# First batch of a two-layer graph network: degrees by groups of four row tiles, with units of two chunks in between

### What does this kernel compute?

```python
# B, N, D, H = 8, 2048, 256, 1024
d_inv_sqrt = (jnp.sum(adj, axis=-1) + 1e-05) ** (-0.5)
adj_norm = d_inv_sqrt[..., :, None] * adj * d_inv_sqrt[..., None, :]
support = jnp.einsum('bni,io->bno', x, w0)
x = layernorm(x + jnp.einsum('bnm,bmo->bno', adj_norm, support) + bias0)
agg = epsilon * x + jnp.einsum('bnm,bmd->bnd', adj, x)
h = silu(rmsnorm(jnp.einsum('bnd,dh->bnh', agg, w1) + b1, rms_w))
x = layernorm(x + jnp.einsum('bnh,hd->bnd', h, w2) + b2)
```

### Which lines change?

For the first batch the row tiles are loaded, summed and turned into degrees in four groups of four, each with its own fold matmul, and each group's x pairs are loaded behind its tiles. Units of chunks 0 and 1 run in a new order, in which twelve of the sixteen stand between the groups (chunks 0 and 1 accumulate in different PSUM banks); the remaining four follow the last group. The first weight product (`times_w(0)`), the last two transposes, the loads of adjacency by nodes and the first chunk's residual sums move to later units. ScalarE's sums of the first batch write their copy into `at` and no longer into PSUM. In all batches a unit's eight products with the high half now come before its four with the low half, and TensorE waits for the low half only between them. The diff is cut; VectorE's order mirrors ScalarE's.

```diff
@@ -128,7 +128,11 @@
            (6, 4): [8], (6, 6): [9], (7, 0): [10], (7, 2): [11], (7, 4): [12], (8, 0): [13], (8, 2): [14], (8, 7): [15]}
-EARLY_PAIRS = 0
+FIRST_ORDER = ((0, 0), (0, 1), (0, 2), (0, 3), (1, 0), (1, 1), (1, 2), (1, 3), (0, 4), (0, 5), (1, 4), (1, 5),
+               (0, 6), (0, 7), (1, 6), (1, 7))
+FIRST_NODE_LOAD_AT = {**NODE_LOAD_AT, (1, 7): [], (2, 1): [9], (2, 3): [], (2, 4): [10], (2, 6): [], (2, 7): [11]}
+FIRST_NODE_SUM_AT = {**NODE_SUM_AT, (1, 7): [], (2, 1): [8], (2, 3): [], (2, 4): [9], (2, 6): [], (2, 7): [10]}
+FIRST_LATE_T_AT = {(1, 5): [15], (1, 7): [14]}
...
@@ -190,6 +194,8 @@
         w2_in = sum_rows[:, :].rearrange("p (h d) -> p h d", d=D)
+        spare = at[:, 0:2 * QUADS, (NT - LATE_TILES) * P:N]
...
@@ -201,7 +207,9 @@
         THIRD, X1_PLACE, AGG_PLACE, FEAT_PLACE, SUM_PLACE = 0, 1, 2, 3, 7
-        FIRST_PLACES = [3, 4, 5, 6, 0, 2, 1, 7, 3, 4, 5, 6, 0, 2, X1_PLACE, SUM_PLACE]
+        FIRST_PLACES = [3, 4, 5, 6, THIRD, AGG_PLACE, X1_PLACE, SUM_PLACE,
+                        5, 6, SUM_PLACE, X1_PLACE, THIRD, AGG_PLACE, X1_PLACE, SUM_PLACE]
+        EARLY = LU // NJ + UPC // 2
...
@@ -249,7 +257,16 @@
-        def at_unit(c, u):
+        def unit_of(b, c, u):
+            return FIRST_ORDER[c * UPC + u] if b == 0 and c < 2 else (c, u)
+        def early(b, c, u):
+            return b == 0 and c * UPC + u < EARLY
+        def at_unit(b, slot_c, slot_u):
+            c, u = unit_of(b, slot_c, slot_u)
...
@@ -315,8 +332,10 @@
             return act_summed, ACT_TILES + (b - 1) * PART_TILES + k + 1
-        def scaled_at(c, u):
+        def scaled_at(b, c, u):
+            if b == 0 and c in (1, 2) and (c, u) < (2, 4):
+                return {(2, 1): [0, 1], (2, 2): [2, 3]}.get((c, u), [])
...
@@ -437,12 +460,16 @@
                 sp.dma_start(dst, src).then_inc(x1_stored[j % 2], 16)
-            for k in range(NT):
-                load_first(k)
-            for p in range(PAIRS):
-                s = FEAT_PLACE + p // 2
-                used = max(n for n in range(NT) if FIRST_PLACES[n] == s)
-                load_x_pair(0, p, (act_summed, used + 1), (transposed, used + 1))
+            def load_first_pair(p):
+                used = max(n for n in range(NT) if FIRST_PLACES[n] == FEAT_PLACE + p // 2)
+                load_x_pair(0, p, first_sums(used), (transposed, used + 1))
+            for n in range(NJ):
+                for k in range(TPC * n, TPC * (n + 1)):
+                    load_first(k)
+                for p in range(UT * n, UT * (n + 1)):
+                    load_first_pair(p)
...
@@ -498,7 +525,8 @@
                 for q in range(QUADS):
-                    last = act.activation(y_ps[q][:, :], rows_view(k, True)[:, q, :], ACT.Copy,
+                    last = act.activation(spare[:, 2 * q:2 * q + 2, :],
+                                          rows_view(k, True)[:, q, :].rearrange("p (t n) -> p t n", t=2), ACT.Copy,
...
@@ -519,8 +547,10 @@
             def split_x(b, t):
-                if t == 0:
-                    act.wait_ge(dinv_ready, b + 1)
+                if b == 0 and t % TPC == 0:
+                    act.wait_ge(dinv_ready, t // TPC + 1)
+                elif t == 0:
+                    act.wait_ge(dinv_ready, b + NJ)
...
@@ -532,16 +562,17 @@
             def split_unit(b, c, u):
-                if c < NJ and u == 0:
-                    act.wait_ge(transposed, b * NT + TPC * (c + 1))
+                chunk, part_of = unit_of(b, c, u)
+                if chunk < NJ and part_of == 0:
+                    act.wait_ge(transposed, b * NT + TPC * (chunk + 1))
...
                 act.wait_ge(unit_free, b * UNITS + c * UPC + u + 1)
-                act.copy(ring_view(unit_hi, b, c, u), at_unit(c, u)).then_inc(hi_ready, 1)
+                act.copy(ring_view(unit_hi, b, c, u), at_unit(b, c, u)).then_inc(hi_ready, 1)
             def split_agg(b, c):
-                act.wait_ge(unit_free, b * UNITS + UPC * (c + 1) + RING)
+                act.wait_ge(unit_free, b * UNITS + (UPC * (c + 1) if b or c else 2 * UPC - 2) + RING)
...
@@ -568,11 +599,40 @@
             act.copy(w0s[:, :, 0, :], w0_in).then_inc(w0_hi, 1)
-            for k in range(NT):
-                sum_first(k)
-            for p in range(EARLY_PAIRS):
-                for t in range(UT * p, UT * (p + 1)):
+            def sum_tiles(*tiles):
+                for k in tiles:
+                    sum_first(k)
+            def split_group(g):
+                for t in range(TPC * g, TPC * (g + 1)):
                     split_x(0, t)
+            def slots(*numbers):
+                for n in numbers:
+                    split_unit(0, n // UPC, n % UPC)
+            sum_tiles(0, 1, 2, 3)
+            split_group(0)
+            slots(0, 1)
+            sum_tiles(4, 5, 6, 7)
+            split_group(1)
+            slots(2, 3)
+            sum_tiles(8)
+            slots(4)
+            sum_tiles(9)
+            slots(5)
+            sum_tiles(10)
+            slots(6)
+            sum_tiles(11)
+            slots(7)
+            split_group(2)
+            slots(8, 9)
+            sum_tiles(12)
+            slots(10)
+            sum_tiles(14)
+            slots(11)
+            sum_tiles(15)
+            split_group(3)
...
@@ -658,19 +717,33 @@
                 pool.tensor_tensor(rstd[:, :], var_eps[:, :], minus_half[:, 0:TPC], ALU.pow).then_inc(rstd_ready, 1)
-            pool.wait_ge(deg_ready, 1)
-            pool.tensor_tensor(dinv[:, :], deg[:, :], minus_half[:, :], ALU.pow).then_inc(dinv_ready, 1)
-            for u in POOL_UNITS[0]:
-                split_unit(0, 0, u)
+            def invert_group(g):
+                tiles = slice(TPC * g, TPC * (g + 1))
+                pool.wait_ge(deg_ready, g + 1)
+                pool.tensor_tensor(dinv[:, tiles], deg[:, tiles], minus_half[:, tiles], ALU.pow).then_inc(dinv_ready, 1)
+            def slots(first, end):
+                for n in range(first, end):
+                    if pool_splits(n // UPC, n % UPC):
+                        split_unit(0, n // UPC, n % UPC)
+            invert_group(0)
+            slots(0, 2)
+            invert_group(1)
+            slots(2, 8)
+            invert_group(2)
+            slots(8, 12)
+            invert_group(3)
...
                             invert(b)
-                        for j in normalised_at(c, u):
+                        for j in normalised_at(b, c, u):
                             find_rstd(b, j)
-                        if pool_splits(c, u):
+                        if pool_splits(c, u) and not early(b, c, u):
...
@@ -719,12 +794,22 @@
                 dve.wait_ge(hi_ready, b * UNITS + c * UPC + u + 1)
-                dve.tensor_tensor(ring_view(unit_lo, b, c, u), at_unit(c, u),
+                dve.tensor_tensor(ring_view(unit_lo, b, c, u), at_unit(b, c, u),
                                   ring_view(unit_hi, b, c, u).bitcast(F32), ALU.subtract).then_inc(dve_lo, 1)
+            def find_group(g):
+                dve.wait_ge(sums_folded, g + 1)
+                tiles = slice(TPC * g, TPC * (g + 1))
+                folded = fold_ps[:, TPC * g * QUADS:TPC * (g + 1) * QUADS].rearrange("p (t q) -> p t q", q=QUADS)
+                for q in range(QUADS):
+                    rows = slice(q * QP, (q + 1) * QP)
+                    last = dve.tensor_scalar(deg[rows, tiles], folded[rows, :, q], DEG_EPS, None, op0=ALU.add)
+                last.then_inc(deg_ready, 1)
             def find_deg(b, tiles):
-                dve.wait_ge(sums_folded, b + 1)
+                dve.wait_ge(sums_folded, b + NJ)
...
@@ -747,14 +832,44 @@
                 .then_inc(w0_ready, 1)
-            for k in range(NT):
-                sum_first(k)
-                if k < NT - LATE_TILES:
+            def transpose_tiles(*tiles):
+                for k in tiles:
+                    sum_first(k)
                     transpose_rows(0, k, True)
-            find_deg(0, NT)
-            for p in range(EARLY_PAIRS):
-                for t in range(UT * p, UT * (p + 1)):
+            def split_group(g):
+                for t in range(TPC * g, TPC * (g + 1)):
                     split_x(0, t)
+            def slots(*numbers):
+                for n in numbers:
+                    split_unit(0, n // UPC, n % UPC)
+            transpose_tiles(0, 1, 2, 3)
+            find_group(0)
+            split_group(0)
+            slots(0, 1)
...
+            transpose_tiles(12)
+            slots(10)
+            transpose_tiles(13)
+            slots(11)
+            find_group(3)
+            split_group(3)
...
@@ -798,7 +910,7 @@
                 def add_eps(j):
-                    wait_lo(dve, b, UPC * (j + 1))
+                    wait_lo(dve, b, UPC * (j + 1) if b or j else 2 * UPC)
...
@@ -821,19 +933,21 @@
                     for u in range(UPC):
+                        if early(b, c, u):
+                            continue
...
                             add_eps(j)
-                        if u == 2:
```

(107 more changed lines are left out.)

### What does the profiler show before the change?

The page is one execution under the profiler, slowest core; times in us unless marked ns, Lnnn a source line. Parts: engine busy times, 40 slices in busy tenths (PEclk is TensorE's granted clock), DMA queues, the critical chain, the costliest instruction groups (busy, mean ns, idle before and its releaser), DMA issues. The chain is left out here.

```text
span 2417.6 us, 32243 instructions
## 1 busy us (share of the span) xinstructions
PE 2279.4 (94%) x11024; PEld 1913.9 (79%) x11024; DVE 1905.6 (79%) x2899; ACT 1612.9 (67%) x2621; POOL 1091.9 (45%) x811
## 2 busy tenths in 40 slices
PE   0499999999999999999999999978999999999997
PEld 0388888888888888888888888867888888888886
DVE  3577777777777787787787687447999999999997
ACT  4457656747756756756755754438888888888884
POOL 0233433334334333343244243236676767676763
PEclk9999999999999999999999999989999999999998
DMA  9658958957966966966975961111212222222211
GB/s 199 129 124 190 218 130 191 230 130 179 229 140 160 231 155 154 231 161 142 237 169 134 238 143 44 61 55 38 77 58 75 60 72 61 71 63 70 70 45 53
DMA packets 170660, 315.18 MB, mean 130 GB/s; under 512 B 30464, under 2 KB 81152, under 8 KB 163328
## 3 DMA queue, kind: packets, MB, share of 16 engines
q1 hardware_dynamic: 165888, 296.34, 52.2%
q10 hardware_dynamic: 4608, 16.78, 1.9%
HBM read 262.68 MB, written 50.33 MB: 129 GB/s over the span
## 5 line engine op out<-in xcount | busy, mean ns | idle before, releaser
L540 ACT CAST unit_hi<-at 128x1024 fp32r<-128x1024 f32 x512 | 536.7, 1049 | 429.4 <-PE bank L928 428.4
L926 PE MATMUL bank<-unit_hi,feat 128*128 128x512 f32 x2048 | 801.9, 392 | 14.3 <-DVE unit_lo L722 10.8
L927 PE MATMUL bank<-unit_lo,feat 128*128 128x512 f32 x2048 | 798.8, 390 | 0.0
L928 PE MATMUL bank<-unit_hi,feat 128*128 128x512 f32 x2048 | 798.5, 390 | 0.0
L722 DVE TENSOR_TENSOR unit_lo<-at,unit_hi 128x1024 fp32r<-128x1024 f32 x368 | 475.2, 1297 | 262.8 <-ACT unit_hi L540 261.1
L643 POOL TENSOR_TENSOR unit_lo<-at,unit_hi 128x1024 fp32r<-128x1024 f32 x144 | 361.6, 2511 | 706.7 <-ACT unit_hi L540 706.7
L926 PEld LDWEIGHTS bank<-unit_hi,feat 128*128 128x128 f32 x2048 | 385.3, 188 | 101.5 <-POOL unit_lo L643 7.6
L928 PEld LDWEIGHTS bank<-unit_hi,feat 128*128 128x128 f32 x2048 | 385.4, 188 | 81.0
L927 PEld LDWEIGHTS bank<-unit_lo,feat 128*128 128x128 f32 x2048 | 385.4, 188 | 77.7
L1324 PE MATMUL bank<-w2s,s_hi 128*128 128x512 f32 x1024 | 365.8, 401 | 3.2 <-DVE out L1215 3.2
L1141 POOL TENSOR_TENSOR sum_sq<-sum_sq,sq 128x512 f32<-128x512 f32 x224 | 293.0, 1308 | 78.1 <-ACT sq L1107 37.8
(11 more groups left out here) (96 smaller groups left out, 2933.7 us busy)
## 6 DMA issues: line engine op xcount, KB each, us to landing
sum_rows<-adj SPq DMA_DIRECT2D x400, 256.0 KB, 5.1
third<-adj SPq DMA_DIRECT2D x148, 256.0 KB, 6.6
x_rows<-adj SPq DMA_DIRECT2D x148, 256.0 KB, 6.6
feat_x<-x SPq DMA_DIRECT2D x256, 64.0 KB, 4.6
third<-x SPq DMA_DIRECT2D x512, 32.0 KB, 3.8
x_scratch<-x SPq DMA_DIRECT2D x32, 512.0 KB, 6.2
agg_scratch<-agg_rows ACTq DMA_DIRECT2D x32, 512.0 KB, 6.4
agg_raw<-agg_scratch SPq DMA_DIRECT2D x32, 512.0 KB, 4.1
```

Source lines behind the costliest of these rows:

```text
L540: act.copy(ring_view(unit_hi, b, c, u), at_unit(c, u)).then_inc(hi_ready, 1)
L926: pe.matmul(out, f_hi, hi[:, tt, :], start=(t == 0), stop=False)
L927: pe.matmul(out, f_hi, lo[:, tt, :], start=False, stop=False)
L928: last = pe.matmul(out, f_lo, hi[:, tt, :], start=False, stop=(t == NT - 1))
```

### How long did it take before?

| | us |
|---|---|
| median of three runs | 2419.34 |
| the profiled execution, its own time | 2419.42 |
| its span in the trace | 2417.6 |
| TensorE busy | 2279.4 (94%) |
| VectorE busy | 1905.6 (79%) |
| ScalarE busy | 1612.9 (67%) |
| GpSimd busy | 1091.9 (45%) |

### Faster or slower?

The edit saved 1.3% of the run time.

The change took the kernel to 2388.36 us (median of four runs, 2387.02 to 2388.99) against 2419.57 us for the kernel before, measured beside it: a ratio of 0.9872, 95% interval 0.9857 to 0.9887, or 31 us less.

What follows compares the result with a forecast made beforehand. The prediction took DMA to bound the first hundred microseconds and TensorE the rest. 33 us of early units minus 10 of later resumption is 23, less 3 of stalls: about 20 us net, so 2399.3 us, range 2391 to 2411.

Steps and rivals of the forecast that it cites:

- Twelve units are worth 33 us: First batch, loading phase: twelve units of chunks 0 to 3 run while later tiles land, 33 us, the gain's upper bound.
- The last row tile lands later: First batch loads: x pairs of three groups, 1.57 MB, about 7 us, land ahead; last degree chain starts at about 92.5.
- Unit thirteen follows 10.5 us behind that tile's sum: Behind the last group's degrees: start no sooner than 103, 3 us more for interleaving, so 106; TensorE resumes 10 us later.
- 3 us of stalls where the first chunk ends: First batch: first chunk's weight product, two late transposes and x loads squeezed into four units, 3 us of stalls.
- The low-half order: Product order within units: can remove at most the few listed TensorE waits, about 1 us, counted as nothing.
- The strongest way to the other side: First batch loading: four degree chains of 10.5 us stop loads, unit thirteen at 145 us, 2435 us; chance of slower 0.05.

### Why was the prediction wrong?

The direction and the mechanism were right; 20 us less was forecast and 31 us less measured, outside the range. **The main cause of the gain is that twelve units run while TensorE would stand idle during the loading**: with the same loads and group degrees but those units put behind the last group, the kernel took 2420.32 us instead of 2388.36. **What made the forecast miss is the product order** (a unit's eight products with the high half ahead of its four with the low half), a term counted as nothing: with that order alone the kernel before took 2408.18 us instead of 2418.13. In the account below, unit thirteen is the first unit behind the last group's degrees, and the first later fold is the matmul near the end of the first batch that folds the next batch's sums.

- *Twelve units are worth 33 us.* Right: moving them back behind the last group delayed the first later fold by 33.04 us. (Chunks 0 to 3 have 32 units, not the 64 that the forecast names; nothing hangs on it.)
- *The last row tile lands later, at about 92.5 us, since x pairs go ahead.* Right: its sum started at 92.41.
- *Unit thirteen follows 10.5 us behind that tile's sum, and 3 us more for the interleaving: 106 us.* Too late; it was 99.94. The chain took 7.53 us, against 10.53 before, mostly because the power on a quarter of the columns took 1.01 us instead of 2.92 and the first product no longer waits for the low half. The last sum had ended at 94.98 and its fold started at 95.03, so unit twelve, ahead of it on TensorE, did not hold it up. In the changed kernel with the old product order it did: the fold then came at 98.10, and unit thirteen at 104.62, near the forecast.
- *3 us of stalls where the first chunk ends.* Too small. The later units of the first batch gave back 6.8 us: from the first product at 95.99 to the first later fold 171.78 us passed before, and from unit thirteen to that fold 145.95 after, which is 25.8 less instead of 32.6. The listed waits there are 2.11 us for the high half and 2.28 us for the residual sum, and the clock was below full after each (0.68 in 108 to 113 us, 0.59 in 127 to 131). Unit thirteen's 6 us too many and these 3.8 too few partly cancel: the first batch gained 21.9 us net, close to the 20 forecast. That closeness is partly luck, for it needs the new product order too: in the changed kernel with the old order the stalls behind unit thirteen were 8.4 us, the first batch gained 15.6, and the whole kernel 14.
- *The low-half order can remove about 1 us, counted as nothing.* This is the step that failed. It rested on the waits listed between 100 and 1500 us, which are 2.5 and 0.5 us, so 3 in all and not 1. First, that stretch left out the end of the last batch, where waits of 0.97 and 3.00 us stood and the granted clock fell behind them to a mean of 0.72; the order saved 5.0 us there. Second, the list is too low: a batch's wait was listed with 0.36 us, but the product behind it started 0.75 us after the one ahead of it instead of 0.23, because the recorded end of a matmul (0.39 us long) lies behind the start of the next. With the order alone the six batches between folds became 5.9 us shorter, where the list has 3: an ordinary one 0.77 us, and two that had further short waits 1.0 and 1.7. The Trainium skill says in "Trainium Kernel Development and Optimization", under Performance Expectations, that matmul busy time is a poor metric of how close a kernel is to roofline, because matmuls are pipelined; the trace agrees: TensorE's busy time in 800 to 1000 us went from 199.64 to 200.00 us, 0.36 more, while the batch that fills most of that stretch shortened from 186.48 to 185.71 us, by 0.77.
- *The strongest way to the other side, a slowdown to 2435 us: degree chains that stop the loading.* It didn't occur; the throughput stayed between 209 and 243 GB/s from 7.5 to 92.5 us.

The two parts also help each other. The order alone was worth 10 us and the groups with the old order 14 us, 24 together, but the change gained 31. Most of the rest is in the first batch: the order moved its later fold by 6.3 us with the groups and by 0.4 us without them (about 1 us, if the later loading in that trace is allowed for). There TensorE restarts behind each group's fold, and with the old order each restart stood idle 1.3 to 1.7 us longer, until the low half was made; the groups create these restarts, and the order shortens them. How the 6.3 us divide among them was not measured.

Open: what of the 6.8 us of stalls behind unit thirteen another order of the first chunk's copy, the late transposes, residual sums and x loads would remove wasn't tried.

### What carries over to other kernels?

When an engine idles through a loading phase, cut the dependence that holds it (here one sum over all tiles) into groups, and price the gain as the moved work minus the delay of the last group's own chain and the stalls of the work squeezed behind it. A consumer that needs two operands made one behind the other should start with the products of the first; the value of that is read from start-to-start spacing and from landmarks such as one instruction per batch, not from a list of waits. Take in the waits of the whole kernel, its last batch too, before a term is set to nothing.

### What did the runs show of the hardware?

The granted clock isn't settled by the length of a wait alone. The same wait of 2.58 us for a low half in the last batch, with the same code around it, was followed by a clock of 1.00 in the changed kernel and in the one with the order alone, but by a mean of 0.64 in the one with its twelve units behind the groups. A window of the changed kernel, then the wait and two windows of that one (bounds, length, then busy time and count of PE, PEld, DVE, ACT, POOL, then the mean of TensorE's clock, DMA share, GB/s):

```profile
...
1559.00:1565.00 6.00, 6.00 (x28) 4.81 (x26) 0.67 (x1) 0.00 (x0) 0.00 (x0) 1.00 0.00 0
...
```

```profile
...
1591.62 2.07 PE L1013 MATMUL bank<-unit_lo,feat 128*128 128x512 f32 x4 [2.58 <-DVE unit_lo L775]
...
```

```profile
...
1587.00:1592.00 5.00, 2.42 (x11) 1.73 (x10) 5.00 (x3) 1.05 (x1) 1.28 (x1) 0.94 0.00 0
1592.00:1596.00 4.00, 4.00 (x13) 3.10 (x13) 0.70 (x1) 0.00 (x0) 0.00 (x0) 0.64 0.00 0
...
```

The stretch from the last batch fold to the first dense product took 210.88 us there (1393.20 to 1604.08), against 209.41 in the changed kernel and 209.42 in the one with the order alone: 1.5 us for the same code. This is one profiled execution of each; why the clock fell in one of them is not shown.

GpSimd's power took 2.92 us on 16 columns and 1.01 us on 4, about a third of the time on a quarter of the columns.
